# A transformer block on one core: each engine's order of work written out as a list

## The diff under test

The greedy simulation, its durations, biases and needs are deleted. In its place stand one letter string for each engine, one letter a step; `plan()` deals the steps of each kind out in their old inner order. Three more things move: the zeroing of the second half of `k_z` is no step any more but stands before all steps of GpSimd; the blanking of the scatter area ("fill", `scr_s`) stands after the first two expert loads ("raw_e") in SyncE's list; an assertion that routing comes early enough names another step. The ring of 12 probabilities and the values in twos stay.

```diff
-MM, LDW, SWITCH = 0.427, 85.0, 100.0
-LAG = {"pe": 200.0, "dve": 60.0, "act": 60.0, "pool": 100.0, "sp": 2300.0}
-BIAS = {"ffn": 1976, "lead": 1.128, "ffn_late": -400, "score": 3586, "score_first": 418, "shared": 0, "later": 11, "mix": 322, "early": 295}
...
+LETTERS = {
+    "pe": {"x": "xpose", "p": "proj", "s": "score", "n": "turn_max", "e": "escore", "v": "values",
+        "o": "turn_out", "g": "gate", "u": "up", "d": "down", "r": "rest", "k": "rank", "t": "turn_x",
+        "l": "lift", "w": "project"},
+    "dve": {"a": "stats", "n": "norm", "x": "store_xt", "v": "vstore", "l": "logit", "b": "gates", "r": "rope",
+        "k": "route", "h": "split_low", "s": "silu", "y": "mix", "z": "resid", "f": "final_dve"},
+    "act": {"a": "root", "b": "sub", "c": "evac", "x": "xround", "t": "tanh_b", "k": "softmax", "h": "split",
+        "i": "take_e", "e": "exp", "o": "out", "j": "take_x", "g": "tanh", "u": "copy_u", "s": "high",
+        "d": "chunk_out", "l": "lifted", "w": "at"},
+    "pool": {"i": "low_e", "c": "causal", "h": "hidden", "l": "low", "t": "scatter", "y": "scatter_y",
+        "m": "mark", "f": "final_pool"},
+    "sp": {"a": "save", "i": "raw_e", "j": "save_e", "f": "fill", "o": "ones", "q": "load_group",
+        "w": "load_e", "x": "load_x", "y": "load_y", "r": "load_xe", "s": "store"},
+}
+ORDER = {
+    "pe":
+        "xppppppppgguuxsspxsspspssppppspxpppspdsdpsgurssprspspsgguudnrspspespepsspdpssprpgsesudgesusgsusgrudssgrs"
...
+        "swwsesggueeusstegusgsusdeesreevesedeesseeressevseeedeesesdrreseseevseeseseeseveeeeenesseeeeveseeseseeees"
+        "veseseeseesseeveeseeseseeveseeeeeeeeneveeeeeeeeveeoeeeleeeveeowwvlowwlww",
+    "dve":
...
+        "msmmmsmmmmmmmmmmmmmmsmmmsmmssmmmmmmmmmmmmmmssmmmsmsmmmmmmmmmmmmmmmmmmmmmyyymmmmmyyymmmyzmzmmyyymyyyyyyyyy"
+        "myyyyyymyzmzyzyzyyyyzzf",
+    "act":
...
+        "wweugeugejsdeugsugeeseeeeeeedeseeeeeeeeedeeeeeeeeeeeeeeeeeeeeeeeeeeeeeeoeeeeeeeeeeeeeeeeeeeeeeeeeeeeeeee"
+        "eeeoleeeeewwolwwlww",
+    "pool":
...
+    "sp":
+        "aaaaaaaaaaaaijoqifijjijiijijijjqxwwxwxxwxwxwwxxwxxwwxwxqxwxwwwxxwxwxwwxxrwxxwxwwyyyyyyyyyyyryyyryssysrss"
+        "sss",
+}
...
+def last_max(b):
+
+    return ("max", b, TPB * (BLOCKS[b][1] + 1) - 1, BLOCKS[b][1], GROUP - 1)
...
-        "zero": ("pool", [("zero",)]), "fill": ("sp", [("fill",)]), "ones": ("sp", [("ones",)]),
+        "fill": ("sp", [("fill",)]), "ones": ("sp", [("ones",)]),
...
+    left = {kind: iter(queue) for kind, (_, queue) in streams.items()}
+    steps, m_slots = [], []
+    for engine, letters in ORDER.items():
+        emptied = 0
+        for letter in letters:
+            if (engine, letter) == ("dve", "m"):
+                step = m_slots[emptied]
+                emptied += 1
+                steps.append(step)
+                if step[0] == "max" and step == last_max(step[1]):
+                    steps.append(("negate", step[1]))
+                continue
+            step = next(left[LETTERS[engine][letter]])
+            steps.append(step)
+            if step[0] in M_KINDS:
+                m_slots.append((M_KINDS[step[0]], *step[1:]))
...
-    steps, gu_slots, m_slots, _ = plan()
+    steps, gu_slots, m_slots = plan()
...
-        assert steps.index(("route", 4)) < min(steps.index(("turn_out", b)) for b in range(N_BLOCKS) if BLOCKS[b][1] >= 2)
+        assert steps.index(("route", 4)) < min(steps.index(("divide", b)) for b in range(N_BLOCKS) if BLOCKS[b][1] >= 2)
...
+            nc.gpsimd.memset(k_z[:, 1, :, :].rearrange("p h t -> p (h t)").bitcast(F32), 0.0).then_inc(s_zero, 1)
...
-                if step[0] == "zero":
-                    after(pool, s_rope, ("rope", NB - 1, KINDS - 1))
-                    nc.gpsimd.memset(k_z[:, 1, :, :].rearrange("p h t -> p (h t)").bitcast(F32), 0.0)\
-                        .then_inc(s_zero, 1)
```

More of the change, by code:

```diff
@@ L130 @@
 GU_KINDS = ("proj", "rank", "gate", "turn_x", "lift", "project")
-MM, LDW, SWITCH = 0.427, 85.0, 100.0
-LAG = {"pe": 200.0, "dve": 60.0, "act": 60.0, "pool": 100.0, "sp": 2300.0}
-LANDS = {"fill": 15000.0, "scatter": 2500.0, "scatter_y": 3000.0, "load_e": 6000.0, "save_e": 6000.0, "raw_e": 3000.0}
-BIAS = {"ffn": 1976, "lead": 1.128, "ffn_late": -400, "score": 3586, "score_first": 418, "shared": 0, "later": 11, "mix": 322, "early": 295}
-ROUNDED = ("gate", "up", "down", "rest")
-TILED = ("values",)
@@ L140, in mode_of @@
[L140 to L168, removed]
@@ L171 @@
[L171 to L179, removed]
@@ new lines @@
+ORDER = {
+    "pe":
+        "xppppppppgguuxsspxsspspssppppspxpppspdsdpsgurssprspspsgguudnrspspespepsspdpssprpgsesudgesusgsusgrudssgrs"
+        "susegsusdsdgssugsesrussdgsrusesrgsseuddrgndsrsusrsgsusdsgdsersudssegssusrsrsgsedsusgsdsrsussvssegesusdse"
+        "rsrsgsusgeedseusesergeveusdsgsessrsusedesgsudeedrersoekveredsesreeguekenvesedeedsesreegeveesreueesgesesu"
+        "esvesesesesdsegsueesveessesdsesesesesrsgsesvssresessessesesesdsesesusesvsesgsesdsesusesgsesusesesesesvse"
+        "esresrsgsesuseesdeoeevenreessedesgeseusvesdseesgseussegsvsesessesseuseesrsesrseesdesesvseesgesesgseessus"
+        "vseserseoesedseesgesesvsrsesesesesesesdesesersesvsesuseesusesevsesedsesergeuedenesgseesvsdesresesressees"
+        "usesevsesessesesgseesusesdsesvseesgsusesersesdesevoeengesesuseesgesseuseesvsesdsesesseresesvseserseseset"
+        "sesesvsesedsgesrseesusedsesvsesrgesseuseestdsesedgserseesdesveseseudeserrrgenvsesesdsseessressedsesreses"
+        "usesvsegeoeuenestsessesesvsesesdseesrsdsrsgseesuegevuneeseseestesevsesdseesrsedsesrsesesgsusegesovseseus"
+        "dserssetsesesvsdsgsersesusesegsesuesestesvsesdsrseesdsresesgseseugeuensesevssedestesresedsresgsusegseuvs"
+        "esesesessteesdesdsrresvseseesgesesueesvesgesuesetseseoesevsedessegesusegsuesevesdesereseresesveseoesedse"
+        "sedsersesevesesrestesesgesetseusesevesgeseoeuevneessgesedseuseessressderessvesgesuesesdseesseeveseresets"
+        "eedsrseesvsesegseseuessevesesgeteoeuendsesvessegeseuesesresdesersegsueesvsessesestesesvsesedsedesserrese"
+        "sgesesuesesvsesgesesteusesevsesedsresegesgseeuseeusvesedesersesesesevsedseseressedesresesvseestseesgeses"
+        "ueoeveentsegesuesegesugeesveusesedesedrresesvsdesesresesderessvesestesesesessesesgeugsuevestseesgguudedr"
+        "reoevesetsesedesseresevedseresesesesegeuessevegesuesestseevseeggeuuedenesederereveeseedsesvsrdrsotslsese"
+        "swwsesggueeusstegusgsusdeesreevesedeesseeressevseeedeesesdrreseseevseeseseeseveeeeenesseeeeveseeseseeees"
+        "veseseeseesseeveesseeseeseveseeeeeeeeneveeeeeeeeveeoeeeleeeveeowwvlowwlww",
+    "dve":
+        "aanhaxharhrvhlnnrxsmmshmmhmrmmxnvrlxrmmrmmrmsmmvmlmrsmsmmmrmmrmvmlrmmsmmsmsmmmbsmmmsmmmsmmmmsmmsmmmsmmsm"
+        "bmmmmmsmmmmsmmsmmmmmsmmmmmmsmmsmmmmmmmsmmsmkmmsmmmmmsmmkmmsmsmkmmkmmsmmkmmmmsmmmmmmkmmsmmmmmmmmmbmmmmmmm"
+        "smmmmmmmmmmmmmmmmsmmmmmmmmmsmmmmmmmmmmsmmmmmsmmmmsmmmmmmmmmmmmmmmsmmmmsmmmmmmmmmmmsmmmmmmmmmmmmmmmmmmmmm"
+        "msmmbmmsmmmmmmmmsmmmmmmmmmmmmmmmmsmmmmmmsmmmmmsmmmmsmmmmmmmmmmmmmmmmmmsmmmmmmmmmmmmmsmmmmsmmmmmmmmmsmmmm"
+        "mmmmmmmmmmmsmmmmmmmmmmsmmmmmmmmmmsmmmmsmmmmmmmmmmmmmsmmmmmmsmmmmmmmmmmmmsmmmmsmmmmmmmmmmmsmmmsmmmmmmmmmm"
+        "smmsmmmmmmmmmmmmmmsmmmmmmmmsmmmmmmsmmmmsmmmmmmmmmmmmmmmmmmsmmmmmmsmmmmmmmsmmmmmmmsmmmmmmmmmmmmmsmmmmmmms"
+        "mmmmmmmsmmmmmmsmmmmmmmmmmmmmmmsmmmmmmmmsmmmmmsmmmmmmsmmmmmmmmmmmmmmmmsmmmmsmmsmmsmmmmmmmmmmmmmmmmmmmmssm"
+        "msmmsmmmmmmmmmmmmmsmmmsmmssmmmmmmmmmmmmmmssmmmsmsmmmmmmmmmmmmmmmmmmmmmyyymmmmmmyyymmmyzmzmmyyymyyyyyyyyy"
+        "myyyyyymyzmzyzyzyyyyzzf",
+    "act":
+        "bahhbahxcchccccbahbuaughgxcccsccscccccxcugcxsugugccscccceseugetugsutgugesdugssugugeugsesugseugsisuedsgug"
+        "suegsugsuegesugteusgsdeeugeeeeeusgeeugiseoeeugeeuesgseeekedeeusgeeseeeeeeeeeseeeuegeeueeegeeeoeeeeeeeies"
+        "eeeugeeeseeeueeeegeeeeueeeguesesegdeueeeseeegeeeeeuetesgeeoeieeeeeuuegeeseeesegeeeeieeuegeeeeeeeseeeeeee"
+        "eeeieedeeusgeeeeeuegeeseeuseieeegeeeeeeueeeeseseogeeueegieeuegseeeeeeuegeeeeueeeeeeeseegeeedeejeeeseeeus"
+        "geseeeuegeeeeeesejeeeugesedeeeseeoeeedeeugeeeeeueesgeeeesjeedeeueegueegeseeeeeseeeejeeougeesdeugeeeseeje"
+        "deugeeeuegsejeeseeeedeeugeeusgeeeseejeedeugeuegeeseeseejeeeeeoeeduegeeeeuegeeseeejeeseueogeeeueegeedeese"
+        "eseeeoeeeeeeejeeeedeuegeeeeseejueegeeeseeuegeedseeueegeeeeseeeejeedeeoeeeeugeeeeseeeeugjeeeeeseeueegeeue"
+        "geeeeseesdeeeeejeeeeduegeeeeeuseejgeeeeeseeugeeueegeeseeedeeseeeeeoeedeejeeeeeuegeejeeuegeesuesgeeuegees"
+        "edeeseeeeoedeeeeeeejeeeugugeejsseeuguegdeeseeeeseeeejeeeeeeedeuegeeeuegejeeseeseuuegeegeeseedeeeesoejlee"
+        "wweugeugejsdeugsugeeseeeeeeedeseeeeeeeeedeeeeeeeeeeeeeeeeeeeeeeeeeeeeeeoeeeeeeeeeeeeeeeeeeeeeeeeeeeeeeee"
+        "eeeoleeeeewwolwwlww",
+    "pool":
+        "hlhlhlhlhlhlhhlhlhlhlhlclhhmlhillchihlihlilhlhhllhcchlhlihlhlhlilicchcctthiltttthtilitthlthtittilchtcltc"
+        "lchthlmhiitiitllthiiitihttttlttiiiihlcthcliccihilithtllhiitiihlhttllhlhhlcchlcclhlhylhclcchclhlyyyhlyhly"
```

(199 more changed lines are left out.)

1 line of the change is left out of this document (removed).

## The program it belongs to

```python
xn = _layernorm(x, axis=-1)
x = x + _L0_attn_ref(xn, ...) + _L0_ffn_ref(xn, ...)

# attention: causal, rotary, grouped heads
q = q * cos + rotate_half(q) * sin
k = k * cos + rotate_half(k) * sin
attn = jnp.einsum('bikgd,bjkd->bkgij', qg, k) * scale
attn = jnp.where(causal, attn, jnp.finfo(dt).min)
p = jax.nn.softmax(attn.astype(jnp.float32), axis=-1).astype(dt)
out = jnp.einsum('bkgij,bjkd->bikgd', p, v).reshape(b, t, H * D) @ Wo

# feed-forward: top 2 of 8 experts, and a gated shared expert
top_w, top_i = jax.lax.top_k(jax.nn.softmax(logits, axis=-1), K)
top_w = top_w / jnp.sum(top_w, axis=-1, keepdims=True)
h = jax.nn.silu(g) * u
expert_out = jnp.einsum('besi,eih->besh', h, w_down)
return moe_out + shared_out * shared_gate
```

## Where the time went without the edit

| | before |
|---|---|
| median of 3 runs | 620.74 us (619.73 to 621.31) |
| the profiled execution, its own time | 620.81 us |
| its span | 619.0 us |
| TensorE matmul busy | 544.7 us (88%), 3672 instructions |
| TensorE weight load busy | 317.2 us (51%) |
| VectorE busy | 494.0 us (80%) |
| ScalarE busy | 474.1 us (77%) |
| GpSimd busy | 298.8 us (48%) |
| mean granted TensorE clock | 0.972 of full speed |
| DMA | 76.79 MB, mean 124 GB/s |

### Profiler output for the unedited kernel

The page is one execution under the profiler, slowest core; times in us unless marked ns, Lnnn a source line. Parts: engine busy times, 40 slices in busy tenths (PEclk is TensorE's granted clock), DMA queues, the critical chain, the costliest instruction groups (busy, mean ns, idle before and its releaser), DMA issues.

```text
span 619.0 us, 11835 instructions
## 1 busy us (share of the span) xinstructions
PE 544.7 (88%) x3672; PEld 317.2 (51%) x3738; DVE 494.0 (80%) x1044; ACT 474.1 (77%) x1082; POOL 298.8 (48%) x380
## 2 busy tenths in 40 slices
PE   0788869998999999999999999999999999999773
PEld 0445647765355555555555455355554554655231
DVE  8887958978999998888888888678888647776482
ACT  5864426777788988887787777988898988889862
POOL 3022625657887658424354466253434444643343
PEclk9998979999999999999999999999999999999975
DMA  8211630004144653640343562524434346321713
GB/s 289 64 47 31 223 77 2 2 2 145 48 158 138 228 176 97 230 165 10 112 122 120 202 222 64 194 77 145 124 108 178 120 139 213 107 108 35 264 60 119
DMA packets 36286, 76.79 MB, mean 124 GB/s; under 512 B 11392, under 2 KB 25728, under 8 KB 32080
## 3 DMA queue, kind: packets, MB, share of 16 engines
q1 hardware_dynamic: 32992, 67.89, 33.9%
q0 software_dynamic: 3232, 8.15, 3.5%
HBM read 53.45 MB, written 25.07 MB: 127 GB/s over the span
## 4 chain that ended last, share of the span: by engine, by line
PE 55%; DVE 15%; ACT 11%; issue 10%; POOL 4%; DMA 2%; SPq 0%; POOLq 0%; ACTq 0%; DVEq 0%
PE ps_m L1469 16%; PE ps_e L1491 13%; PE ps_gu L1546 9%; PE ps_d L1566 7%; ACT prob L1057 7%; DVE mx L1295 5%; PE ps_o L1509 4%; DMA land<-in_wex 2%; DVE y_all L1356 2%; PE ps_m L1472 2%; PE ps_gu L1421 1%; ACT u_sb L1086 1%; PE ps_gu L1491 1%; DVE y_all L1227 1%; DVE stats L1160 1%
## 5 line engine op out<-in xcount | busy, mean ns | idle before, releaser
L1295 DVE TENSOR_REDUCE mx<-ps_m 128x1 f32<-128x512 f32 (+3 forms) x640 | 364.5, 611 | 68.2 <-PE ps_m L1469 31.0
L1057 ACT ACTIVATE prob<-ps_e 128x512 bf16<-128x512 f32 (+3 forms) x592 | 291.8, 540 | 48.9 <-PE ps_e L1491 38.2
L1469 PE MATMUL ps_m<-k_z,q_st 128*128 128x512 bf16 (+3 forms) x602 | 203.6, 353 | 8.7 <-DVE mx L1295 4.0
L1491 PE MATMUL ps_e<-qte,k_z 128*128 128x512 bf16 (+3 forms) x567 | 184.8, 352 | 11.0 <-ACT prob L1057 6.2
L1469 PEld LDWEIGHTS ps_m<-k_z,q_st 128*128 128x128 bf16 x640 | 60.4, 96 | 102.5 <-DVE mx L1295 78.4
L966 POOL TENSOR_TENSOR work<-u_sb,work 128x256 f32<-128x256 f32 x94 | 67.8, 727 | 90.6 <-DVE work L1344 87.7
L1491 PEld LDWEIGHTS ps_e<-qte,k_z 128*128 128x128 bf16 x592 | 55.7, 97 | 72.6 <-ACT prob L1057 52.7
L979 POOL TENSOR_TENSOR h_lo<-work,h_hi 128x256 fp32r<-128x256 f32 x63 | 47.2, 751 | 67.5 <-ACT h_hi L1093 67.1
L1546 PE MATMUL ps_gu<-x_r,ws_gu 128*128 128x256 f32 x352 | 67.0, 317 | 8.1 <-DVE work L1344 6.0
L956 POOL TENSOR_SCALAR_AFFINE_SELECT prob<-prob 128x512 bf16<-128x512 bf16 x64 | 41.6, 651 | 50.6 <-ACT prob L1057 48.6
L986 POOL DMA_INDIRECT scr_y<-land,goes_to x46 | 45.0, 978 | 30.8 <-issue 21.7
(11 more groups left out here) (139 smaller groups left out, 607.6 us busy)
## 6 DMA issues: line engine op xcount, KB each, us to landing
we<-scr_w SPq DMA_DIRECT2D x23, 1280.0 KB, 6.3
scr_w<-we SPq DMA_DIRECT2D x8, 1280.0 KB, 8.0
land<-in_wex SPq DMA_DIRECT2D x8, 640.0 KB, 4.9
scr_s<-in_blank SPq DMA_DIRECT2D x1, 2967.0 KB, 11.5
land<-scr_s SPq DMA_DIRECT2D x23, 128.0 KB, 2.1
ws_gu<-scr_y SPq DMA_DIRECT2D x10, 256.0 KB, 5.4
x_in<-in_x SPq DMA_DIRECT2D x8, 256.0 KB, 3.4
out<-y_all SPq DMA_DIRECT2D x8, 256.0 KB, 2.3
```

Of the source, the lines that this page charges most:

```text
L1057: nc.scalar.activation(prob[:, n % P_RING, off:], e_bank(step)[:, off:], ACT.Exp, scale=SCALE).then_inc(e_exp, 1)
L1295: nc.vector.tensor_reduce(mx[:, i % TPB, h, kb:kb + 1], ps_m[:, slot % M_BANKS, 0:width(i, kb)], AX.X, ALU.max).then_inc(m_free, 1)
L1469: mm = pe.matmul(bank, q_st[:, g % HALF, i * P:(i + 1) * P], k_z[:, g % HALF, h, kb * BLK:kb * BLK + w], start=True, stop=kb < qb)
L1491: mm = pe.matmul(e_bank(step)[:, off:], k_z[:, BLOCKS[b][0] % HALF, h, j * P:(j + 1) * P], qte[:, b % QTE_RING, off:], start=True, stop=True)
```

## On the chip

Run time went down by 7.0%.

The changed kernel takes 576.27 us (median of 4 runs, 576.10 to 577.32), against 620.24 us for the kernel before on the same chip; the ratio is 0.9296 with a 95% interval of 0.9273 to 0.932. That is 44 us less, four times what was forecast, and outside the range of 602 to 620. (Two of the letter strings quoted with the diff above, one of TensorE and one of VectorE, are off by a few letters; the counts in the text are from the kernels themselves.)

A forecast was written before the change was run, and what follows sets the result against it. The prediction took TensorE to bound the kernel in the middle, with the two ends looser. Its terms, 2 + 3 + 5 = 10 us, came off 620.7 us for 611 us, range 602 to 620.

The forecast's parts named there:

- TensorE bounds the middle, the old order keeps it 95% busy, so 2 us can be won there: Middle: TensorE busy 48.23 of 50 us between 400 and 450 us; a new order wins 2 us over the whole middle.
- The early term: Early end: zeroing at the start on idle GpSimd, first expert load before the blanking, about 10 us sooner; 3 us counted.
- The late term: Late end: last down projection's copy moves up most of nine us, mixing then ends before the last block; 5 us counted.
- The strongest way to the other side: Middle: rigid lists make engines wait in line; TensorE idle 5 to 8% loses 14 us, kernel 625 us; slower 0.15.

## Looking back

### Why the prediction was wrong

The direction was right. The change forecast as worth 10 us was worth 44.

**The main cause.** The new lists let the engines wait less for each other; all of the gain but 6.5 us is of the lists. With the old lists and only the two moves (blanking behind the first expert load, zeroing at the start) the kernel took 613.65 us; with the new lists too it took 576.27, 37.4 us less. By TensorE's work, some 10 us of this come in its first sixth, which starts earlier, 20 between half and nine tenths of it, and 8 in the rest. VectorE's waits for scores were 57.9 us before, 61.3 with the moves alone and 37.0 after; the waits of TensorE's weight loads for VectorE were 78.4, 75.9 and 52.7. When TensorE kept its new list and VectorE, ScalarE and GpSimd got lists by the old rule, the kernel took 630.17 us, more than the 620 of before, and VectorE waited 79.1 us for scores. So TensorE's new list by itself doesn't carry the gain; what carries it is that the lists meet each other.

**The step that failed: "TensorE bounds the middle, the old order keeps it 95% busy, so 2 us can be won there".** The middle, here from a sixth to nine tenths of TensorE's work, gave 23.1 us. Busy time is the time in which at least one matmul is under way, and a matmul of 128x512 lasts 0.39 us, while the next may begin before it ends; where they follow more closely, the same ones fill less time. With all 3738 matmuls recorded, the run with old lists and the moves had 551.3 us of TensorE busy, the changed kernel 519.0. In 200 us of the middle, busy time rose 4% while weight loads rose 7.5% in number. What was to be read is the 78.4 and 52.7 us that TensorE's weight loads waited for VectorE and ScalarE (in part while earlier matmuls still ran), with VectorE 42.9 and 41.3 us busy of 50 (from 300 and from 400 us on) and ScalarE 40.4 and 44.3: no engine was at its limit there, and order cost all of them time. With the new lists VectorE is busy for 46.6 of the 50 us from 300 on. Where VectorE already had 47.3 us of 50 (150 to 200 us), the new lists won little, 3.0 us over that third of the work; that the one is the reason of the other was not tested.

**The early term, 3 us, was 17.3.** That is the first sixth of TensorE's work. The mechanism was right: the first expert load took 14.91 us behind the blanking, 5.4 ahead of it, and the stall went. Its size was off: the load was to come 10 us sooner, and only 3 us of that were counted, but TensorE, VectorE and ScalarE stood for 5.6 to 5.9 us and GpSimd for 11.7, and behind the stall TensorE's clock was granted at 0.57 of full speed between 85 and 90 us, near the lower level of 1.2 GHz. The moves alone gave 7.6 us of the 17.3, net of a price that was not foreseen: on an "idle GpSimd" the early zeroing (a memset of 3.70 us) held up a VectorE cast and delayed the start by 1.95 us. The other 9.7 us are of the new lists, a gain for which the prediction had no term: the first transposition begins at 12.81 us against 15.40, in spite of that delay, and the first transposed scores at 53 us against 101, so that ScalarE was 71.2 us busy in the first 110, against 59.8.

**The late term, 5 us, was 4.3.** The size is near, in part by luck: it was read off 5.0 us of idle TensorE, and only one of its two steps held. The copy of the last down projection moved from 9.5 us behind it to 0.8 us, as was said. The mixing did not end before the last block: it begins at 531 us, is dealt out between the steps of the end, and its last step ends at 565.3, 9.0 us before the span does.

**The strongest way to the other side did not come true, but it is real.** It said that rigid lists make every engine wait in line where they don't match the real durations, for 625 us. Two runs with lists that don't meet were slower still: with TensorE's new list, or with its old list spread, and the lists of VectorE, ScalarE and GpSimd dealt out by the old rule, the kernel took 630 and 632 us.

**What fell, and what stays open.** The theory that bunches in TensorE's list (two scores or two escores in a row, feed-forward runs) slowed the kernel before explains a part only: writing 87 alternations of score and transposed score as pairs in the new list cost 11 us, undoing 57 such pairs in the old one won 2.5, and spreading the old one, with the others dealt out anew by the old rule, cost 19. Moving feed-forward steps together in 31 places of the new list cost 3 us or nothing (579.03 us). No simple property of one list was found that carries the 20 us between half and nine tenths of the work. Those 20 us follow the lists, by two runs that changed from one set to the other at half of TensorE's work (599.93 and 603.34 us): the stretch took 224.6 us with the old lists there after the new, and 207.4 with the new there after the old. How much VectorE's, ScalarE's and GpSimd's lists each carry was not tried: with any one of them exchanged for the old one, by the dependencies written in the old `plan()`, the engines come to wait for each other in a circle and the kernel never ends. So that the lists meet is shown as a whole; which places in them matter stays open.

### What to carry to other kernels

With engines that execute in fixed order and pass work through two banks, look at waits in both directions between the same two engines; where A waits for B and B for A, and both have idle time, the order may be the limit and not either engine's speed. Then work on the order of all lists together: here 37 us lay in it, and a new list for one engine with the others dealt out by the old rule lost them all. Judge TensorE by the busy time and the waits of its weight loads, not by its matmuls' busy time. And keep a bulk transfer behind the small load that an in-order engine will stand before.

### What the runs showed of the hardware that was not expected

A GpSimd memset of 128x4096 fp32 (3.70 us) held two VectorE casts of 128x4 for 2.0 us, until it ended, but not the VectorE statistics beside it (1.34 us, as before). A 640 KB load took 14.91 us when issued just behind a 2967 KB one, and 5.4 us when issued ahead of it. Around and after 5.6 us of standstill (80.5 to 86.1 us) TensorE was granted 0.57 of its clock between 85 and 90 us, and 1.00 from 90 on. The same 3738 matmuls had 551.3 or 519.0 us of busy time, though a 128x512 matmul took 386 and 385 ns, by how closely they followed each other.
